# Cross attention: eight exponential blocks in the ring, and the turns five steps behind the scores

**Profiler page.** The page is one execution under the profiler, slowest core; times in us unless marked ns, Lnnn a source line. Parts: engine busy times, 40 slices in busy tenths (PEclk is TensorE's granted clock), DMA queues, the critical chain, the costliest instruction groups (busy, mean ns, idle before and its releaser), DMA issues. The chain is left out here.

```text
span 1872.7 us, 57738 instructions
## 1 busy us (share of the span) xinstructions
PE 1839.2 (98%) x13454; PEld 1136.9 (61%) x13454; DVE 1469.4 (78%) x4212; ACT 1124.4 (60%) x3581; POOL 1067.1 (57%) x1722
## 2 busy tenths in 40 slices
PE   6999999999989999999999999999999999999998
PEld 4788888888876554444444445555555555555543
DVE  7799999999979725555555566679999999999989
ACT  4799989998975454444444455455555555555543
POOL 4144444466730005666666666666766776767766
PEclk9999999999999999999999999999999999999999
DMA  5555555565414762000000032122222222222201
GB/s 174 154 128 129 131 125 123 124 160 135 119 32 177 279 249 89 28 28 28 14 28 28 28 121 63 55 79 77 69 78 74 67 82 72 68 82 73 68 25 56
DMA packets 161975, 174.24 MB, mean 93 GB/s; under 512 B 49905, under 2 KB 148594, under 8 KB 159858
## 3 DMA queue, kind: packets, MB, share of 16 engines
q1 hardware_dynamic: 159730, 165.05, 30.2%
q0 software_dynamic: 2176, 8.39, 1.2%
HBM read 112.41 MB, written 60.98 MB: 93 GB/s over the span
## 5 line engine op out<-in xcount | busy, mean ns | idle before, releaser
L1608 POOL TENSOR_TENSOR o_side<-o_side,o_tmp 128x256 f32 (+1 forms) x528 | 397.4, 753 | 190.2 <-POOL o_side L1608 73.4
L1369 PE MATMUL e_pv<-e_vw,e_xhi 128*128 (+1 forms) x1600 | 475.9, 379 | 0.0
L1299 ACT ACTIVATE big<-e_pv,gates 128x128 f32<-128x128 f32 x800 | 227.9, 368 | 279.4 <-PE e_pv L1369 277.9
L1736 ACT ACTIVATE o_tmp<-o_py,gates 128x256 f32<-128x256 f32 x528 | 221.9, 474 | 193.1 <-PE o_py L1808 134.1
L805 ACT ACTIVATE c_ex<-c_sm,c_nmax 100x361 f32<-100x361 f32 x512 | 302.4, 594 | 33.4 <-DVE c_nmax L689 22.3
L1808 PE MATMUL o_py<-o_whi,a_chi 128*128 128x512 f16 x800 | 303.9, 380 | 1.1 <-issue 0.6
L1369 PE MATMUL e_pv<-e_vw,e_xlo 128*128 (+1 forms) x800 | 303.2, 379 | 0.0
L1808 PE MATMUL o_py<-o_whi,a_clo 128*128 128x512 f16 x800 | 303.1, 379 | 0.0
L1808 PE MATMUL o_py<-o_wlo,a_chi 128*128 128x512 f16 x800 | 303.0, 379 | 0.0
L689 DVE CUSTOM_DVE_ANT_0 c_sm<-c_ps,c_mbias 100x361 f32<-100x361 f32 x512 | 270.1, 529 | 34.3 <-PE c_ps L892 27.6
L1244 DVE TENSOR_SCALAR e_acc<-e_pv,gates 128x128 f32<-128x128 f32 x400 | 121.8, 346 | 221.4 <-PE e_pv L1369 221.3
(11 more groups left out here) (172 smaller groups left out, 3240.1 us busy)
## 6 DMA issues: line engine op xcount, KB each, us to landing
qk<-e_out SPq DMA_DIRECT2D x16, 1600.0 KB, 5.2
c_kst<-k_parts SPq DMA_DIRECT2D x128, 180.5 KB, 3.4
a_q<-qk SPq DMA_DIRECT2D x64, 200.0 KB, 2.4
a_k<-qk SPq DMA_DIRECT2D x64, 200.0 KB, 2.5
v<-e_out SPq DMA_DIRECT2D x20, 640.0 KB, 3.3
a_v<-v SPq DMA_DIRECT2D x64, 200.0 KB
c_ctx<-in_ctx_t SPq DMA_DIRECT2D x32, 361.0 KB, 3.6
e_wst<-in_v_w POOLq DMA_DIRECT2D x8, 1024.0 KB, 8.4
```

Of the source, the lines that this page charges most:

```text
L1299: act.activation(tmp[:, hh, e, :], p_v[:, hh, 1, e * PD:(e + 1) * PD], ACT.Copy, scale=gate).then_inc(s_av, 1)
L1369: last = pe.matmul(p_v[:, hh, half, :], a[:, c, bass.ds(t * P, P)], vw[:, bass.ds(col + (w * DC + c) * VW, 512)], start=j == 0, stop=j == ...
L1608: pool.tensor_tensor(side[:, x.t, :], side[:, x.t, :], tmp[:, slot(x, r), j, :], ALU.add).then_inc(s_pool, 1)
L1736: act.activation(tmp[:, slot(x, r), j, :], p_y[:, q, j, :], ACT.Copy, scale=gate).then_inc(s_av, 1)
```

**Timings so far.**

| | before |
|---|---|
| median of 3 runs | 1874.32 us (1874.13 to 1876.52) |
| the profiled execution's own time | 1874.45 us |
| its span | 1872.7 us |
| TensorE matmul busy over the span | 1839.2 us (98%) |
| VectorE, ScalarE, GpSimd busy | 1469.4, 1124.4, 1067.1 us (78%, 60%, 57%) |
| first and last exponential of the sequences seen from 110 us on | 109.7 us, 543.5 us |

**Task.**

```python
# x: (32, 100, 256), ctx: (32, 361, 256), mask: (32, 100, 361)
Q, K, V = layernorm(x) @ Wq.T + bq, ctx @ Wk.T + bk, ctx @ Wv.T + bv
scores = einsum('bhqd,bhkd->bhqk', heads(Q), heads(K)) / sqrt(16)
attn = softmax(where(mask, scores, -max), axis=-1)
A = einsum('bhqk,bhkd->bhqd', attn, heads(V)).merge_heads()
x = x + tanh(g_xattn) * (A @ Wo.T + bo)
x = x + tanh(g_ffn) * expert_routed_attention(layernorm(x))
```

**Change tried.** The ring of exponential blocks grows from four to eight. The turn's lag goes from four steps to five, and the copies of the turned block (VectorE from five to six, ScalarE from four to five) and the attend (six to seven) go one step later with it. So do the three pieces of work behind the attend: the turn of the reciprocals (step 6 to 7), the copy of the turned reciprocals on ScalarE (7 to 8), and the normalization on VectorE (9 to 10). The projection, the keys, the values and the residual keep their steps. To make room, two small constants now lie in the tile `gates`, which is not otherwise in use at that time; the start clears the larger ring.

```diff
+EXPS = 8
-    LAG_T, LAG_C, LAG_E, LAG_A = 4, 5, 4, 6
+    LAG_T, LAG_C, LAG_E, LAG_A = 5, 6, 5, 7
     ACT_COPIES = (1, 4, 7, 10, 13, 15)
...
-                    if i == 9 and not is_first(b):
+                    if i == 10 and not is_first(b):
                         normalize(b.before())
...
                 act.wait_ge(s_sm, XH * b.n + h + 1)
-                at_least(act, s_t, XH * b.n + h - 3)
-                act.activation(ex[:, h % 4, 0:SK], sm[:, h % 4, :], ACT.Exp, scale=-1.0,
+                at_least(act, s_t, XH * b.n + h + 1 - EXPS)
+                act.activation(ex[:, h % EXPS, 0:SK], sm[:, h % 4, :], ACT.Exp, scale=-1.0,
...
-                    if i == 7 and not is_first(b):
+                    if i == 8 and not is_first(b):
                         copy_rt(b.before())
                     if i in (8, 11, 14) and not is_last(b):
                         values(b.next(), (8, 11, 14).index(i))
...
-                                        ex[:, h % 4, c * KW:(c + 1) * KW], k.ident[0:SQ, 0:SQ])
+                                        ex[:, h % EXPS, c * KW:(c + 1) * KW], k.ident[0:SQ, 0:SQ])
...
-            behind = {6: (turn_rden,), 14: (project, 0), 15: (project, 1)}
-            behind_last = {6: (turn_rden,), 11: (project, 0), 12: (project, 1)}
+            behind = {7: (turn_rden,), 14: (project, 0), 15: (project, 1)}
+            behind_last = {7: (turn_rden,), 11: (project, 0), 12: (project, 1)}
...
-    c.ex = m.sbuf("c_ex", [SQ, 4, SKP])
-    c.ones, c.bvb, c.tgbo = m.sbuf("c_ones", [P, P]), m.sbuf("c_bvb", [P, DC, P]), m.sbuf("c_tgbo", [P, D])
+    c.ex = m.sbuf("c_ex", [SQ, EXPS, SKP])
+    c.ones, c.tgbo = k.gates[:, 0:P], m.sbuf("c_tgbo", [P, D])
+    c.bvb = k.gates[:, P:P + DC * P].rearrange("p (c e) -> p c e", c=DC)
```

More of the change, by code:

```diff
@@ L1881, in constants, with cross_inputs @@
     return k
-def cross_inputs(nc, ctx):
+def cross_inputs(nc, ctx, k):
     c = Constants()
@@ L1934, in flamingo @@
             with ExitStack() as innermost, ExitStack() as own:
-                c = cross_inputs(nc, innermost)
+                c = cross_inputs(nc, innermost, k)
                 queries = stage_queries(nc, k, own, c, big, x, g_xattn, g_ffn, wq, bq, ctx_t, (wk, wv, wo), (bk, bv, bo), q_parts)
```

**Effect.** Slower: a run takes 0.59% more time than it did.

| | before | after |
|---|---|---|
| median | 1874.51 us (1874.13 to 1877.19) | 1887.25 us (1886.78 to 1887.34), 5 runs each |
| ratio to before | | 1.0059, 95% interval 1.0047 to 1.0070 (the quotient of the two medians is 1.0068) |
| the profiled execution's time, span | 1874.45, 1872.7 us | 1886.98, 1885.2 us |
| first and last score load (`c_ps`) | 57.3, 541.9 us | 57.8, 553.8 us |
| mean period of a sequence (start of the fourth to start of the 29th) | 15.30 us | 15.66 us |

The change costs 12.7 us. In the profiled executions, from the first to the last score load it takes 496.0 us instead of 484.6, 11.4 us more; the start adds 0.5 us and everything behind the last scores 0.6. Nearly all of the loss thus arises in the sequences, 0.36 us in each of the steady ones.

What follows compares the result with a forecast made beforehand. TensorE was taken to bound the cross attention, with no work added or removed. The sum was -1 us for the waits, +0.5 at the end and 0 elsewhere: 1874.0 us, range 1869.5 to 1878.0.

Steps and rivals of the forecast that it cites:

- TensorE bounds the cross attention: Cross attention, 300 to 400 us: TensorE's matmuls busy all 100 us, loads 86.8; VectorE and ScalarE have 8 to 10 to spare.
- a gap of 0.15 us four times a sequence: TensorE, behind each attend before the next scores: 0.155 us each, taken as the attend's own tail, which stays.
- the deeper ring and the later turn: They address the turn's wait for the exponential, 1.7 us in 300, and ScalarE's for a free block, 4.6; at most 2 us for TensorE.
- the 1 us that the sum took off for it: Term of the sum for the waits that the deeper ring and later turn address: -1 us.
- the full steps would grow to about 1.5 us and the empty ones shrink to about 0.6: TensorE's steps: the attend, 0.65 us, moves from 1, 5, 9, 13 to 2, 6, 10, 14; empty about 0.6, full about 1.5.
- The step that failed: VectorE needs about 0.9 us for a copy and a masking; it lags in short steps, catches up in long; two score buffers fit.
- 0 elsewhere: Term of the sum for everything besides the waits (-1 us) and the end (+0.5 us): no change.
- VectorE's extras: VectorE's residual and low keys: said to fall into steps without a copy, which helps it; no size of their own.
- The rival that the prediction named: Short steps make TensorE wait for VectorE 0.15 us a sequence, 5 over 32: 1879 us; slower by over 0.2% given 0.18.
- The 0.5 us allowed for the last sequence's normalization: Last sequence: the normalization one step later may cost 0.5 us, +0.5 at the end in the sum.

**Why the prediction was wrong.**

The forecast was 1874.0 us, no change; measured were 1887.25 us against 1874.51, slower by 0.59% (0.47 to 0.70). The miss isn't one of size alone: the sum put nothing down for TensorE's waits for VectorE in the short steps, from which nearly the whole loss came.

The main cause: the change puts the attend (48 small matmuls in four groups a sequence) from TensorE's steps 1, 5, 9 and 13, which hold only scores and a turn, into steps 2, 6, 10 and 14, which already hold keys, values or projection. The steps left empty shrink from 1.3 us to 0.45, and in or right behind them TensorE waits for VectorE, whose copy and masking of a head take 0.9 us in order. The period of a sequence grows from 15.30 to 15.66 us. From the first to the last score load that makes 11.4 of the 12.7 us. The attend's move alone, with nothing else of the change but the work behind it, gave 1881.69 us against 1875.23 for the kernel before beside it, and a period of 15.51 us. The whole change with the rest of the work moved along, so that the attend stood alone again, gave 1877.28 us (ratio 1.0006, 0.9997 to 1.0016: no difference shown). The whole change with ScalarE still making six of the copies, but among them the four that TensorE waits for (heads 2, 6, 11 and 14, and head 0 besides), gave 1877.62 us (ratio 1.0013, 1.0003 to 1.0023) and 15.32 us.

Point by point:

- That TensorE bounds the cross attention, that the change adds it no work, and that a gap of 0.15 us four times a sequence is the attend's own tail: right as far as the traces tell. The gap stands behind the attend in every kernel run, 79 times in the 300 us after the change as before, and in the changed kernel it moved from the start of steps 2, 6, 10 and 14 with it to the start of steps 3, 7, 11 and 15.
- That the deeper ring and the later turn would give next to nothing: right, though the 1 us that the sum took off for it didn't come. The ring alone made no difference that shows (ratio 1.0007, 0.9997 to 1.0016). ScalarE's waits for a free block, 4.6 us in 300, vanished without a gain in time. The turn's wait for the exponential, 1.7 us in 300, was 2.4 after the change.
- That the full steps would grow to about 1.5 us and the empty ones shrink to about 0.6: the direction was right, the size was off where it mattered. The full ones took 1.57 to 1.84 us. An empty one takes 0.45 where nothing holds it up: the next score load comes 0.36 us behind the turn's first, and that one 0.09 behind its own score load. The forecast had the turn at 0.55, the distance from its first load to the attend, which holds a gap of 0.1 us ahead of the attend.
- The step that failed: VectorE "falls behind in the short steps and catches up in the long; with two score buffers I reckon that just fits", and so "0 elsewhere" in the sum. It didn't fit. A short step of 0.45 us gives VectorE half of the 0.9 us that it needs, and with two buffers each of scores and turned blocks TensorE can't run ahead by the rest. In steps 5, 9 and 13 the next score load follows 0.06 us behind the masking that frees its buffer, the least distance seen. The prediction also weighed the score buffers alone: the turn's two buffers bind as well, 0.06 us behind VectorE's copy in steps 2, 5 and 9. Of what TensorE loses in the short steps it gets little back in the long ones, where VectorE, having caught up, idles. Set against the kernel with the four copies moved to ScalarE, the loss is 0.28, 0.11 and 0.04 us in steps 5, 9 and 13 and 0.09 in step 2, less 0.16 us that came back in steps 6, 10 and 14. In that kernel the next score load in steps 5, 9 and 13 came 0.07 to 0.10 us behind the masking with the steps at 0.45 us, so there the two score buffers do just fit. No run gave the scores or the turned blocks a third buffer, so how the loss divides between the two pairs stays open.
- VectorE's extras, which were to help as they fell into steps without a copy, were among what delays it. The low keys of step 3, 0.60 us, stand right ahead of the copy of head 14 that the turn in step 5 waits for, in a step of VectorE's that has no copy, as forecast, but just before one that has. To move them one step later didn't help either (1887.72 us): step 5 fell to 0.45 us, step 6 rose to 1.86, as the values there wait for the low keys. Before the change the copy that frees the buffer for the turn in step 5 (of head 15) was ScalarE's; the later turn made it that of head 14, which is VectorE's. By the periods, the attend's move makes 0.2 us and the later turn and copies on top of it 0.15.
- The rival that the prediction named, that the short steps make TensorE wait for VectorE, was the right mechanism. It was priced at 0.15 us a sequence and 1879 us; it measured 0.36 us, and 12.7 us in all instead of 5. The 0.5 us allowed for the last sequence's normalization can't be told from the 0.6 us that everything behind the last scores grew by, as that stretch differs by up to 2.9 us between the kernels run (1330.3 to 1333.2 us).

That VectorE takes its work in order belongs to this account: in the changed kernel the copy of head 14 waits behind the low keys. The Trainium skill says so in "PSUM — Partial Sum Buffer", section "Engine vs sequencer instructions": the queues of ScalarE, VectorE and GpSimd are strict FIFO. The trace agrees: the copy of head 14 starts at 310.33 us, 0.50 behind the start of the low keys at 309.83, although TensorE's row of the turn whose block it reads ends (a modelled end) at 309.90, and the load of the turn that waits for it follows at 310.85.

**What to carry to other kernels.**

In a software pipeline, a shift of one stage changes which work shares a step with which. Where two engines are both nearly always busy (here TensorE, and VectorE at 92%) and only two buffers lie between them, write down the length of every step on both engines, before and after, and hold the shortest step of one against the other's work in it; sums and averages over the period say nothing of it. Move the fixed work along with the lag, or give the copies that the short steps need to the engine with room; the deeper buffer elsewhere (here the exponentials') bought nothing, as the shallow ones bind.

**What the runs showed that was not expected.**

The profile names a releaser that can't have been one. After the change it puts 17.5 us of VectorE's idle time (55 times from 110 to 540 us) down to ScalarE's exponential, which frees the block that the masking writes. Below are VectorE's masking of head 11 and ScalarE's exponentials of heads 7 and 8. The masking needs the first of them, as the masked scores have four blocks, and not the second.

```profile
301.62 0.53 DVE L692 CUSTOM_DVE_ANT_0 c_sm<-c_ps,c_mbias 100x361 f32<-100x361 f32 x1 [0.27 <-ACT c_ex L808]
```

```profile
298.36 0.60 ACT L808 ACTIVATE c_ex<-c_sm,c_nmax 100x361 f32<-100x361 f32 x1
...
299.45 0.60 ACT L808 ACTIVATE c_ex<-c_sm,c_nmax 100x361 f32<-100x361 f32 x1
```

And TensorE's score load of head 11:

```profile
301.04 0.12 PEld L895 LDWEIGHTS c_ps<-c_kst,c_qst 128*100 128x100 f16 x1 [0.15 <-issue]
```

The exponential of head 7 had ended at 298.96 us, 2.66 us before the masking began, and in no step was such a distance under 1.90 us on average over the sequences. The score load of head 11 stands at 301.04, 0.58 us ahead of its masking, and 0.58 us is the shortest distance from a score load to its masking in every step that VectorE is early for. So it waited for the scores. A releaser in brackets is worth a look at the times of both ends before a theory is built on it.

A busy share of 100% for TensorE's matmuls stayed 100% while a sequence became 2.3% slower (15.66 against 15.30 us). The loads' busy time, 86.8 to 85.2 us of 100, showed it.

The idle time in a row is less than what the wait costs the step. In step 5 after the change the turn's load shows 0.15 us of idle time, but the step lasted 0.28 us longer than without the wait. The rows give the rest: the turn's load came 0.28 us behind the score's (310.57 and 310.85) instead of 0.09 (305.87 and 305.96 with the four copies moved to ScalarE), since the row counts idle time only from the end of the load ahead, and the next score load came 0.45 us behind the turn's (311.30) instead of 0.36 (306.32). That second delay, 0.09 us, has no entry in the list of waits; the score load came 0.06 us behind the masking that frees its buffer.
